# New values of the second application made inside its first block, one iteration ahead

### What is the reference?

```python
att = 0.5 * masked_softmax(sigmoid(f1_i + f2_j)) + 0.5 * (the same)   # 4 heads, 4096 x 4096, one mask
Xc  = att @ Xw                                     # first application
Xn  = batchnorm(Xc)
emb = batchnorm(elu(Xn @ enc_W.T + b) + Xn)        # encoder MLP
Y   = (att @ emb per head) @ W.T per head          # second application
out = batchnorm(elu(elu(Y) @ dec_W.T + b) + elu(Y))
x   = layernorm(x + out)
x   = layernorm(x + x @ w0 + A x @ w1 + A A x @ w2 + A A A x @ w3)
```

### Which lines change?

The values stage goes away. Four tiles are made ahead of the second application; in its first block, TensorE makes one further tile of values (two products of 128x128) after each step (j, t), the tile for iteration j + 1. VectorE applies the batch norm to a chunk in place in `hT`, one chunk in each iteration, and copies each tile from PSUM into `values`, one step behind TensorE. ScalarE's copies are gone. Block 0 is written out instead of looped. Three of the first four masks of the second application are taken ahead of the encoder MLP on VectorE, the fourth inside step (0, 0). The centering of the hop weights stands behind the whole of iteration 0 instead of behind its left-hand copies. The first load of slot 3 is issued ahead of that of slot 1, which waits for the end of the MLP.

```diff
@@ -312,6 +311,8 @@
 
             at = ((rows * QUARTERS + c) * ITERS + cols * GROUPS + g) * (P * STEPS) + 1
             return adj8_dram[ds(at, P * STEPS)].rearrange("(p t) x -> p (t x)", p=P)
+
+        set_up = NT - CT + 1
 
         passed = {"enc": 0, "dec": CHUNKS // 2}
 
@@ -479,10 +480,10 @@
 
             def second(b, j):
                 it = b * ITERS + j
-                for t in (1, 3):
+                for t in (3, 1) if b == 0 and isinstance(j, int) and j == 0 else (1, 3):
 
                     sp.wait_ge(contracted[t], APP + it + START)
-                    if b == 0 and t == 1 and isinstance(j, int):
+                    if b == 0 and t == 1 and j == 0:
                         for c in range(2):
                             sp.wait_ge(chunk["enc"]["h"][c], CHUNKS // 2 + START)
                     sp.dma_start(ring[:, t].rearrange("p h i -> p (h i)"),
@@ -598,17 +599,21 @@
 
         @block.tensor
         def _(pe):
-            def emb_products(ch):
-
-                c = ch % 2
-                pe.wait_ge(emb_ready[ch % 4], ch // 4 + 1)
-                pe.wait_ge(chunk["emb"]["act"][c], ch // 2 + START)
-                for t in range(CT):
-                    for q in range(PAIRS):
-                        at = t * F + q * P
-                        mm = pe.matmul(chunk_ps[c][:, at:at + P], emb_in[:, ch % 4, q, t * P:(t + 1) * P], wT_sb[:, q, :],
-                                       start=True, stop=True)
-                mm.then_inc(chunk["emb"]["mm"][c], 1)
+            def emb_tile(tile):
+
+                for q in range(PAIRS):
+                    at = 2 * BANK + (tile % 2) * BANK + (tile // 2 % 2 if tile < CT else 0) * F + q * P
+                    mm = pe.matmul(psB[:, at:at + P], hT[:, q, tile * P:(tile + 1) * P], wT_sb[:, q, :],
+                                   start=True, stop=True)
+                return mm
+
+            def emb_ahead(j, t):
+
+                tile = (j + 1) * CT + t
+                if tile < NT:
+                    pe.wait_ge(emb_ready, j + 2)
+                    pe.wait_ge(values_ready, set_up + max(1, tile - CT))
+                    emb_tile(tile).then_inc(values_mm, 1)
 
             def value_tile(tile, at, slot):
 
@@ -723,6 +728,7 @@
                         pe.wait_ge(evacuated, BLOCKS + b - 1)
                     elif a and b == 1:
                         pe.wait_ge(hopw_centered, 1)
+                        pe.wait_ge(values_ready, set_up + NT - CT + 1)
                     use = a * APP + b * ITERS
                     if a == 0 and b == 0:
                         for j in range(ITERS):
@@ -730,6 +736,13 @@
                                 end = t == STEPS - 1
                                 step(j, t, 0, acc, j == 0 and t == 0, j == ITERS - 1 and end)
                                 ahead(j, t)
+                        continue
+                    if a == 1 and b == 0:
+                        for j in range(ITERS):
+                            for t in range(STEPS):
+                                end = t == STEPS - 1
+                                step(use + j, t, 1, acc, j == 0 and t == 0, j == ITERS - 1 and end)
+                                emb_ahead(j, t)
                         continue
                     for t in range(STEPS):
                         step(use, t, a, acc, t == 0, False)
@@ -775,8 +788,10 @@
                 for q in range(PAIRS):
                     mm = pe.matmul(psB[:, at], mean_of[:], hopw[:, q, at], start=q == 0, stop=q == PAIRS - 1)
             mm.then_inc(hopw_mean, 1)
-            for ch in range(CHUNKS):
-                emb_products(ch)
+            pe.wait_ge(emb_ready, 1)
+            for tile in range(CT):
+                mm = emb_tile(tile)
+            mm.then_inc(values_mm, 1)
             application(1)
 
             pe.wait_ge(evacuated, 2 * BLOCKS - 1)
...
@@ -997,9 +1007,6 @@
             act.wait_ge(coefficients_ready, 1)
             act.wait_ge(spilled[1], 16 * APP + START)
             mlp("enc", PARAMS.index("enc_mlp_b"))
-            with act.Fori(0, CHUNKS // 2) as i:
-                for c in range(2):
-                    copy_values(i, c, chunk["emb"]["mm"], chunk["emb"]["act"])
 
 
             def elu_exps(b):
@@ -1356,30 +1363,42 @@
             dve.wait_ge(weights_in, 3 * 16)
 
             bn_coefficients(PARAMS.index("enc_g"), PARAMS.index("enc_b"))
+            dve.wait_ge(mask2_in[0], 16)
+            mask_scores(1, APP, 0, mask8[:, 0])
+            dve.wait_ge(mask2_in[1], 16)
+            mask_scores(1, APP, 2, mask8[:, 1], (0,))
             mlp("enc")
             dve.wait_ge(stats_done, BLOCKS * QUARTERS + CHUNKS)
             bn_coefficients(PARAMS.index("enc_mlp_g"), PARAMS.index("enc_mlp_beta"))
+
             def apply_emb(ch):
-                if ch >= 4:
-                    dve.wait_ge(chunk["emb"]["mm"][ch % 2], (ch - 4) // 2 + 1 + START)
-                apply_bn(emb_in[:, ch % 4], ch, emb_ready[ch % 4])
-
-            for ch in range(4):
-                apply_emb(ch)
-            dve.wait_ge(mask2_in[0], 16)
-            for hh in range(2):
-                mask_scores(1, APP, 0, mask8[:, 0], (hh,))
-                apply_emb(4 + 2 * hh)
-                apply_emb(5 + 2 * hh)
-            dve.wait_ge(mask2_in[1], 16)
-            mask_scores(1, APP, 2, mask8[:, 1])
-
-            for c in range(2):
-                dve.wait_ge(chunk["emb"]["act"][c], CHUNKS // 2 + START)
-
+                apply_bn(hT[:, :, ch * CHUNK:(ch + 1) * CHUNK], ch, emb_ready)
+
+            def keep_emb(tile, tiles, at):
+
+                dve.wait_ge(values_mm, set_up + max(1, tile - CT + 2))
+                dve.tensor_copy(tiles, at).then_inc(values_ready, 1)
+
+            def emb_behind(j, t):
+
+                tile = (j + 1) * CT + t - 1
+                if j == 0 and t == 0:
+                    mask_scores(1, APP, 2, mask8[:, 1], (1,))
+                elif tile < NT:
+                    at = 2 * BANK + (tile % 2) * BANK
+                    keep_emb(tile, values[:, tile], psB[:, at:at + F])
+                if t == STEPS - 1 and j + 2 < CHUNKS:
+                    apply_emb(j + 2)
+
+            apply_emb(0)
+            apply_emb(1)
+            keep_emb(0, values[:, 0:CT].rearrange("p (o e) f -> p o e f", e=2),
+                     psB[:, 2 * BANK:4 * BANK].rearrange("p (e o f) -> p o e f", e=2, o=2))
 
             def second(b, j, t):
                 use = APP + b * ITERS + j
+                if b == 0:
+                    dve.wait_ge(values_ready, set_up + max(1, j * STEPS + t - 2))
                 keep_lhs(use, t, j, b % PAIRS)
                 if t % 2 == 0 and (b or not isinstance(j, int) or j):
                     dve.wait_ge(mask2_in[t // 2], 16 * (b * ITERS + j + 1))
@@ -1418,14 +1437,19 @@
                 ins.then_inc(hopw_ready, 1)
 
             for b in range(BLOCKS):
+                if b == 0:
+                    for j in range(ITERS):
+                        for t in range(STEPS):
+                            second(b, j, t)
+                            emb_behind(j, t)
+                        if j == 0:
+                            center_weights()
+                    continue
                 for t in range(STEPS):
                     second(b, 0, t)
-                    if b and t == 0:
+                    if t == 0:
                         scale_second(b - 1)
-                if b:
-                    elu(b - 1)
-                else:
-                    center_weights()
+                elu(b - 1)
                 with dve.Fori(1, ITERS) as j:
                     for t in range(STEPS):
                         second(b, j, t)
```

More of the change, by code:

```diff
@@ L152, in gnn_kernel @@
     x_half = mid("x_half", [P, QUARTERS - 1, CHUNK])
-    emb_in = placer(region + 4 * (PAIRS * N + NT * F + 2 * SPAN))("emb_in", [P, 4, PAIRS, CHUNK])
     ring_at = region + 4 * (PAIRS * N + NT * F + 2 * PAIRS * SPAN)
@@ L245, in gnn_kernel @@
         chunk = {}
-        for tag, names in (("enc", ("cin", "mm", "exp", "act", "mixed", "h")), ("emb", ("mm", "act"))):
+        for tag, names in (("enc", ("cin", "mm", "exp", "act", "mixed", "h")),):
             chunk[tag] = {n: slots(f"{tag}_{n}") for n in names}
-        emb_ready = slots("emb_ready", 4)
+        emb_ready = sem("emb_ready")
         stats_done = sem("stats_done")
@@ L874, in _ @@
         def _(act):
[L876 to L879, removed]
             act.wait_ge(consts_set, 1)
```

### What did one profiled run look like?

The page is one execution under the profiler, slowest core; times in us unless marked ns, Lnnn a source line. Parts: engine busy times, 40 slices in busy tenths (PEclk is TensorE's granted clock), DMA queues, the critical chain, the costliest instruction groups (busy, mean ns, idle before and its releaser), DMA issues.

```text
span 2368.5 us, 26710 instructions
## 1 busy us (share of the span) xinstructions
PE 2085.6 (88%) x9828; PEld 1032.3 (44%) x9828; DVE 1577.6 (67%) x1559; ACT 2009.8 (85%) x1100; POOL 78.1 (3%) x98
## 2 busy tenths in 40 slices
PE   6988887778777777689999999979989999999998
PEld 2333222222222222253333333334477888888886
DVE  6888776679778876776676767663356554544556
ACT  7999999999999999769999999944467767767777
POOL 0000000000000000000111111001100000000001
PEclk8999899999999999889999999989999999999999
DMA  7999654479997777818898988826657655565556
GB/s 249 355 343 332 268 196 183 183 262 341 327 336 271 288 289 292 293 76 323 328 351 331 353 327 312 320 71 231 248 185 242 204 165 146 143 200 144 146 173 191
DMA packets 208740, 593.18 MB, mean 250 GB/s; under 512 B 16752, under 2 KB 99056, under 8 KB 181648
## 3 DMA queue, kind: packets, MB, share of 16 engines
q1 hardware_dynamic: 195648, 544.35, 65.7%
q0 software_dynamic: 7296, 29.36, 3.4%
q10 hardware_dynamic: 5712, 18.35, 2.1%
HBM read 398.99 MB, written 193.00 MB: 250 GB/s over the span
## 4 chain that ended last, share of the span: by engine, by line
PE 39%; ACT 24%; issue 14%; DVE 12%; DMA 7%; SPq 3%; ACTq 0%; DVEq 0%; POOL 0%; POOLq 0%
PE psA L848 23%; ACT ring L918 12%; DVE ring L1167 8%; ACT ring L895 6%; ACT ring L927 5%; PE psA L684 5%; PE psB L804 5%; DMA early_in<-adj_scratch 3%; PE psB L690 2%; DMA adj_scratch<-mask 2%; DMA scores_scratch<-ring 1%; SPq L432 1%; PE psB L831 1%; SPq L439 1%; ACT adjr L1062 1%
## 5 line engine op out<-in xcount | busy, mean ns | idle before, releaser
L1167 DVE TENSOR_TENSOR ring<-ring,mask 128x2048 f32<-128x2048 f32 x384 | 862.4, 2287 | 287.2 <-ACT ring L927 150.0
L684 PE MATMUL psA<-ring,lhs 128*64 128x512 f32 x3072 | 722.0, 616 | 209.0 <-DVE ring L1167 189.9
L918 ACT ACTIVATE ring<-f_rows,f_half 128x2048 f32<-128x2048 f32 x382 | 743.2, 1989 | 29.1 <-PE psB L690 10.7
L848 PE MATMUL psA<-adjr,right 128*128 128x512 f32 x2688 | 622.2, 392 | 9.9 <-ACT adjr L1062 4.6
L1062 ACT ACTIVATE adjr<-adj 128x2048 fp32r<-128x2048 uint8 x252 | 465.3, 1910 | 167.3 <-PE psA L848 139.1
L848 PEld LDWEIGHTS psA<-adjr,right 128*128 128x128 f32 x2688 | 505.3, 189 | 118.0 <-ACT adjr L1062 4.6
L684 PEld LDWEIGHTS psA<-ring,lhs 128*64 128x64 f32 x3072 | 237.0, 141 | 673.3 <-issue 594.5
L895 ACT ACTIVATE ring<-ring 128x4096 f32<-128x4096 f32 x128 | 461.1, 3602 | 0.0
L690 PE MATMUL psB<-ring,ones 128*32 128x512 f32 x2048 | 246.2, 598 | 0.0
L684 PE MATMUL psB<-ring,lhs 128*64 128x512 f32 x1024 | 228.3, 598 | 12.7 <-DVE ring L1167 11.0
L927 ACT ACTIVATE ring<-ring 128x2048 f32<-128x2048 f32 x128 | 236.5, 1895 | 0.0
(11 more groups left out here) (133 smaller groups left out, 975.6 us busy)
## 6 DMA issues: line engine op xcount, KB each, us to landing
scores_scratch<-ring SPq DMA_DIRECT2D x64, 2048.0 KB, 8.1
ring<-scores_scratch SPq DMA_DIRECT2D x64, 2048.0 KB, 9.3
mask<-in_adjT SPq DMA_DIRECT2D x64, 1024.0 KB, 8.3
adj<-sums_scratch SPq DMA_DIRECT2D x240, 256.0 KB, 2.7
adj<-adj_scratch SPq DMA_DIRECT2D x96, 256.0 KB, 2.7
adj_scratch<-mask SPq DMA_DIRECT2D x64, 256.0 KB, 8.4
mask<-adj_scratch SPq DMA_DIRECT2D x64, 256.0 KB, 3.3
early_in<-adj_scratch SPq DMA_DIRECT2D x64, 256.0 KB, 4.3
```

Source lines behind the costliest of these rows:

```text
L684: mm = pe.matmul(acc[D * hh:D * hh + D, at], lhs[:, t, hh * D:(hh + 1) * D], ring[:, t, hh, at], start=first, stop=last, tile_position=(0, ...
L848: mm = pe.matmul(acc, w[:, g * STEPS + t, k], adjr[:, g, t], start=g + t + k == 0, stop=g == GROUPS - 1 and t == STEPS - 1 and k == 1)
L918: act.activation(ring[:, t, hh], f1, ACT.Tanh, bias=f2_half[:, ds(j * STEPS + t, 1), 2 * q + hh], scale=0.5).then_inc(tanh_done[t], 1)
L1167: dve.tensor_tensor(ring[:, t, hh], ring[:, t, hh], m, ALU.mult).then_inc(masked[t], 1)
```

### What were the times without the change?

| what | us |
|---|---|
| time, median of 3 (2363.52 to 2370.0) | 2367.82 |
| time of the profiled execution | 2370.22 |
| its span | 2368.5 |
| stretch 1050 to 1065: PE, PEld, DVE, ACT busy | 15.00, 15.00, 13.91, 7.17 of 15.00 |
| stretch 1090 to 1120: PE, DVE, ACT busy | 28.80, 19.07, 30.00 of 30.00 |
| VectorE idle before the first mix of the MLP (1005.7 to 1014.31) | 8.59 |
| one batch norm piece, 128x512 (two for each chunk) | 0.546 |
| centering the hop weights, and adding the identity | 2.34, 0.49 |
| mask of one head, 128x2048 | 2.28 |

### Did it help?

Run time went up by 1.2%.

| kernel | median us | runs | ratio to before, 95% interval |
|---|---|---|---|
| before | 2367.36 | 4 | |
| after | 2396.90 (2391.93 to 2399.36) | 4 | 1.0122 (1.0107 to 1.0137) |

The change makes the kernel slower by 29.5 us. The 2367.36 us are the median of the three runs quoted earlier and a fourth. The profiled execution after took 2399.36 us, with a span of 2397.7 us.

What follows compares the result with a forecast made beforehand. VectorE's copies ahead of the masks were to bound block 0: iterations of 20.2 us instead of 14.8, step (7,0) at 1193.5 instead of 1169.6, about 1 us regained; +23 us, the 14.6 us gain included, gives 2390 us, range 2377 to 2398.

Steps and rivals of the forecast that it cites:

- What bounds block 0 now: Block 0, VectorE: mask waits behind the tile copy, so even steps come 9.6 us apart instead of 7.4, 10.6 with batch norm.
- The gain at the start: Start of the second application: almost the whole values stage goes, so step (0,0) starts near 1052.2, 14.6 us earlier.
- The price of the tiles: Block 0, TensorE: 28 added tiles at 0.46 us each, with copies on VectorE of 0.42 us each.
- The way to the other side: Block 0: if copies do not delay masks, TensorE's 7.8 us per pair costs 5.4 against 14.6 gained: 2359 us; faster 0.08.
- The centering of the hop weights: VectorE, ahead of mask (1,0): 2.8 us, free before, now counts; step (1,0) starts at 1073.4 instead of 1080.9.
- The masks taken ahead of the MLP: VectorE before the encoder MLP: masks fill its idle 8.6 us before the first mix and cost nothing.
- Step (7,0): Late in block 0: starts at 1193.5 instead of 1169.6, after five iterations of 20.2 us and two pairs of 9.6.
- the pairs: Block 0, from one even step to the next: 9.6 us, or 10.6 with a batch norm before a new iteration.
- ScalarE win back about 1 us: Behind block 0: ScalarE has about 1 us of lag less and bounds the rest as before.

### Why was the prediction right?

The prediction was 2390 us, slower by 23; the kernel took 2396.9 us, slower by 29.5. The main cause of the loss is the order of VectorE's program in block 0 of the second application: with each copy of a value tile placed one step later, and nothing else changed, the kernel took 2368.93 us, 28.0 us less, which is the time of the kernel before (1.0007, 0.9998 to 1.0016). The forecast had this mechanism, and by it the direction. That it came within 7 us of the size is in part luck: its sum had left out TensorE's clock, 10.9 us on the path, and errors of the other sign, told below, offset part of that.

- **What bounds block 0 now** (forecast: the mask of an even step waits behind the copy of the tile that TensorE makes after the even step before). Right. Even steps were to be 9.6 us apart, or 10.6 with a batch norm between; at full clock they were 9.44 and 10.35 us apart, where ScalarE had allowed 7.4 (14.77 us for an iteration). TensorE's waits for masks rose from 3.4 to 20.2 us. The Trainium skill, "PSUM — Partial Sum Buffer", section "Engine vs sequencer instructions", says that the queues of ScalarE, VectorE and GpSimdE are strictly first in, first out; the trace agrees: the mask at 1074.71 us, whose exponentials were done at 1069.06, ran behind a copy that had left VectorE idle for 3.67 us.
- **The gain at the start** (forecast: step (0,0) 14.6 us earlier, at 1052.2). It was 12.0 us earlier, at 1054.77, 2.6 later than forecast. The step that was mis-sized is the four tiles, forecast at 1.9 us from the mean of the old stage: they took 3.80 us, at half clock (granted 0.55 between 1050 and 1062 us; the levels are 1.2 and 2.4 GHz). Another 0.8 us came in ahead of them: the batch norm coefficients were ready at 1048.32 instead of 1047.53. Step (0,0), also at half clock for the most part, took 6.63 us instead of 3.65. TensorE had been idle for 7.3 us ahead of the tiles. With 30 products put into that pause the clock was 1.00, the tiles took 2.05 us and the step 3.65.
- **The clock inside block 0** was left out of the sum, put at nothing without a reason. Steps after a wait for a mask of 4.62 us (once) and 1.83 us (twice) took 6.29, 5.33 and 5.35 us, 6.0 us over the usual 3.65 in all. With the tiles at the start (1.9 us) and step (0,0) (3.0 us), the low clock added 10.9 us to the path that the forecast did not have. Other steps after waits of 1.83 us ran at 3.65, so such a wait does not set the clock by itself. The Trainium skill, "TensorE: Matmul & The Clock Gate", section "A second HAM failure mode: psum-queue depth-cycling", describes a kernel whose clock swings between its two levels because of brief, frequent pauses between groups of matmuls; the trace agrees, with a granted clock of 0.76 between 1101 and 1108 us and between 1162 and 1169 us, and of 1.00 from 1108 to 1162. The low clock goes with the order: with the 28 tiles left out and the order kept it still cost 8.5 us in block 0, and with the copies one step later TensorE ran without a gap from 1090 to 1180 us at a granted clock of 1.00.
- **The price of the tiles** (forecast: 0.46 us each on TensorE, from eight products in 1.86 us). A tile between two steps moved the next step by 0.74 us, so the forecast of 7.8 us for a pair on TensorE alone was too low (its own 0.46 us, with steps of 3.49, make 7.9): it is 8.45 us. This did not move the sum much, since the masks' order hid most of it: leaving all 28 tiles out of block 0 brought only 6.0 us by the medians (2390.92 us), which is within the spread of the runs.
- **The way to the other side** (forecast: 2359 us if the copies do not hold the masks back) was mis-sized for the same reason. When the copies did not hold the masks back, the kernel took 2368.93 us. TensorE then needs 16.9 us for an iteration, where ScalarE needed 14.8, and that takes back what the start gains. With the tiles left out as well the kernel took 2354.74 us, so the tiles cost 14.2 us in that order.
- **The centering of the hop weights** (forecast: ahead of the first mask of iteration 1, which starts step (1,0) at 1073.4). The order was as forecast. Step (1,0) started at 1079.34, 5.9 us later: 2.6 from the start, 3.0 from the low clock of step (0,0), and 0.3 that were not traced further.
- **The masks taken ahead of the MLP** (forecast: they fill idle time of VectorE and cost nothing). Three masks ran from 1006.36 to 1013.06 us, and VectorE then still waited 2.04 us for ScalarE before the first mix of the MLP. That mix began at 1015.10 instead of 1014.31; 0.6 of these 0.8 us were there before the masks began, and the other 0.2 were not examined. Taken alone the masks were not tried.

Step (7,0) was forecast for 1193.5 us and started at 1203.19: of the 9.7 us of difference, 5.9 arose before step (1,0) and 3.8 behind it. The low clock alone is 10.9 us. Against it stands that the forecast had the pairs too long: 120.2 us from step (1,0) to step (7,0), where they took 117.8 and the low clock 6.0.

Behind block 0 the forecast had ScalarE win back about 1 us. At the scaling of block 0's sums the kernel was 33.2 us behind, at that of the last block 32.8, at the first adjacency product 32.0, and at the end of the profiled executions 29.2. So some 3 us came back in the adjacency products, which no step of the forecast had. From the first start to the last this stage took 645.1 us in the trace of the kernel before and 642.2 in that of the kernel after, and 640.3 to 642.0 in the four variants (one trace each), with the same work in all. ScalarE's idle time before its casts there was 164.5 us after instead of 167.3. What made these differ was not examined.

### What carries over to other kernels?

Work moved into a running loop is priced by where its instructions stand in each engine's program, and not by idle shares. VectorE had some 11 us of 30 free here, and 28 copies of 0.42 us are small beside that, but a copy that waits for the engine which itself waits for the next mask closes a ring of two engines that take turns. Place such a copy behind the work that the other engine needs next, with a buffer to hold the result meanwhile; the two buffers that were there were enough. Then look at the engine that gets the products: its slack was 0.4 us in a pair of steps (7.39 us apart, 6.98 of work), and it got 1.5 us of work more.

### What did the runs show of the hardware?

- A tile of two fp32 products of 128x128 took 0.43 us in a run of such products at full clock (65 records in 7.00 us between 1055 and 1062 us in the kernel before, four for a tile), but moved the next step by 0.74 us when it stood between two steps of 128x64 products. What makes up the 0.3 us was not separated.
- Step (2,0) and step (3,0) of the kernel after had the same wait of 1.83 us ahead of them and the same work; one took 5.33 us and the other 3.65. With the 28 tiles left out and the order kept, four of the five pairs of steps after a wait of 2.62 us were slow (8.78 us instead of 7.09).
